# Moving the next chunk's first projections between the Q, K, V products and the attention rows

## What was changed

The loop over the chunks is cut into three functions: `emit_X1` (load, transpose, qk_in and v_in), `emit_X2` (Q, K, V) and `emit_Y` (scores to stores). The order in which they are emitted is X1(0), X2(0), and then for each c: X1(c+1), Y(c), X2(c+1). Within Y, the twelve score products of the four rows come first, followed by one Exp over all 96 columns, one reciprocal over 32 columns, and the twelve weights; the rows then start at the products with V. The row's later part is as before. Switches for debug output, off in both kernels, are dropped.

```diff
-    for c in range(N_ACH):
+    def emit_X1(c):
         xsrc = bass.AP(x_h.tensor, c * ACH * D, [[D, 128], [128 * D, 4], [1, D]])
         t_xl = dma("gpsimd", Xbf[:, :], xsrc, deps=take("Xbf"), sem=ld_X)
...
         qk_ev = proj_fm(qkwT, qkb_c, qk_in, aw[0], take("qk_in"))
         v_ev = proj_fm(vwT, vb_c, v_in, aw[1], take("v_in"))
+        return {"qk_ev": qk_ev, "v_ev": v_ev}
+
+    def emit_X2(c, st):
         qkv_ev = {}
...
+        return {"qkv_ev": qkv_ev}
+
+    def emit_Y(c, st):
+        qkv_ev = st["qkv_ev"]
+        s_last = None
+        for (i, jj, j) in pairs:
+            def fmul(v, s, i=i, j=j):
+                return v.tensor_tensor(Pb[:, :], Q[:, i * D:(i + 1) * D],
+                                       K[:, j * D:(j + 1) * D], OP.mult)
+            tm = vop(fmul, qkv_ev[("q", i)] + qkv_ev[("k", j)])
+            use("qw", tm)
+            use("kw", tm)
+
+            def fred(v, s, i=i, jj=jj):
+                src = bass.AP(Pb, 0, [[D, 128], [128, 8], [1, 128]])
+                return v.tensor_reduce(Sb[:, pcol(i, jj):pcol(i, jj) + 8], src,
+                                       AX.X, OP.add)
+            s_last = vop(fred, [tm])
+        t_exp = sop(lambda se, s: se.activation(Ebuf[:, :], Sb[:, :], AF.Exp,
+                                                scale=SCALE), [s_last])
+        d_last = None
         for i in range(4):
-            par = i % 2
-            a_tok = {}
-            for jj in range(3):
-                j = [jt for jt in range(4) if jt != i][jj]
-
-                def fmul(v, s, i=i, j=j):
...
-            t_exp = sop(lambda se, s, i=i: se.activation(
-                Ebuf[:, i * 24:(i + 1) * 24], Sb[:, i * 24:(i + 1) * 24],
-                AF.Exp, scale=SCALE), [P.last_tok["vector"]])
...
+            d_last = vop(f2)
+        t_rec = vop(lambda v, s: v.reciprocal(Rb[:, :], Db[:, :]), [d_last])
+        a_tok = {}
+        for (i, jj, j) in pairs:
+            def fa(v, s, i=i, jj=jj):
+                return v.tensor_tensor(Ab[:, pcol(i, jj):pcol(i, jj) + 8],
+                                       Ebuf[:, pcol(i, jj):pcol(i, jj) + 8],
+                                       Rb[:, i * 8:(i + 1) * 8], OP.mult)
+            a_tok[(i, jj)] = vop(fa, [t_rec])
+
+        for i in range(4):
+            par = i % 2
             obuf = ob[par]
...
             o_done_i = lastv
+            use("vw", o_done_i)
...
+
+    stX1 = emit_X1(0)
+    stX2 = emit_X2(0, stX1)
+    for c in range(N_ACH):
+        stX1n = emit_X1(c + 1) if c + 1 < N_ACH else None
+        emit_Y(c, stX2)
+        if stX1n is not None:
+            stX2 = emit_X2(c + 1, stX1n)
```

More of the change, by code:

```diff
@@ L303, in build_program @@
             bk = trb[0]
-            bname = "tr0"
-            bankdeps = [t_xl] + take(bname) + (CONST if c == 0 and i == 0 else [])
+            bankdeps = [t_xl] + take("tr0") + (CONST if c == 0 and i == 0 else [])
             ttr = None
@@ L321, in build_program @@
             xT_guard = []
-            use(bname, tev)
+            use("tr0", tev)
             xT_evacs.append(tev)
         use("Xbf", last_tr)
-        if DEBUG_TAPS and c == 0:
-            use("xT", dma("sync", dbg["dbg_xT"], xT[:, :], deps=xT_evacs,
-                          sem=st_dbgs["dbg_xT"]))
         def proj_fm(wsb, bcols, dst_sb, wtok, wr_guard):
@@ L368, in build_program @@
             for name, src_sb, wsb, brow, wtok, src_ev, banks in (
-                ("q", qk_in, wqT, bq_r, aw[2], qk_ev, (2, 3)),
-                ("k", qk_in, wkT, bk_r, aw[3], qk_ev, (4, 5)),
-                ("v", v_in, wvT, bv_r, aw[4], v_ev, (2, 3)),
+                ("q", qk_in, wqT, bq_r, aw[2], st["qk_ev"], (2, 3)),
+                ("k", qk_in, wkT, bk_r, aw[3], st["qk_ev"], (4, 5)),
+                ("v", v_in, wvT, bv_r, aw[4], st["v_ev"], (2, 3)),
             ):
@@ L404, in build_program @@
                 qkv_ev[(name, i)] = evs
[L406 to L412, removed]
-        for i in range(4):
-            par = i % 2
-            a_tok = {}
-            for jj in range(3):
-                j = [jt for jt in range(4) if jt != i][jj]
-                def fmul(v, s, i=i, j=j):
[L421 to L429, removed]
-            t_exp = sop(lambda se, s, i=i: se.activation(
-                Ebuf[:, i * 24:(i + 1) * 24], Sb[:, i * 24:(i + 1) * 24],
-                AF.Exp, scale=SCALE), [P.last_tok["vector"]])
+        return {"qkv_ev": qkv_ev}
[17 more added lines that the diff above has]
+        d_last = None
+        for i in range(4):
             def f1(v, s, i=i):
@@ L436, in f1 @@
                                        Ebuf[:, pcol(i, 0):pcol(i, 0) + 8],
-                                       Ebuf[:, pcol(i, 1):pcol(i, 1) + 8],
-                                       OP.add)
+                                       Ebuf[:, pcol(i, 1):pcol(i, 1) + 8], OP.add)
             vop(f1, [t_exp])
@@ L443, in f2 @@
                                        Db[:, i * 8:(i + 1) * 8],
[L444 to L454, removed]
+                                       Ebuf[:, pcol(i, 2):pcol(i, 2) + 8], OP.add)
+            d_last = vop(f2)
[9 more added lines that the diff above has]
+            par = i % 2
             obuf = ob[par]
@@ L475, in build_program @@
             o_done_i = lastv
-            if DEBUG_TAPS and c == 0 and i == 0:
-                use("ob0", dma("sync", dbg["dbg_o"], ob[0][:, :],
-                               deps=[o_done_i], sem=st_dbgs["dbg_o"]))
+            use("vw", o_done_i)
             t_obf = vop(lambda v, s, par=par: v.tensor_copy(obf[par][:, :],
@@ L482, in build_program @@
                         [o_done_i] + take(f"obf{par}"))
-            bname = "tr1"
             bk = trb[1]
-            tdeps = [t_obf] + take(bname)
+            tdeps = [t_obf] + take("tr1")
             ttr = None
@@ L497, in build_program @@
                        [ttr] + take(f"oT{par}"))
[L498 to L503, removed]
+            use("tr1", t_oT)
+            vt0 = c * ACH + i * 128
             t_xres = dma("sync", xres[par][:, :],
-                         bass.AP(x_h.tensor, vt0i * D, [[D, 128], [1, D]]),
+                         bass.AP(x_h.tensor, vt0 * D, [[D, 128], [1, D]]),
                          deps=take(f"xres{par}"), sem=ld_xr[par])
@@ L539, in build_program @@
                 xr_parts.append(tx)
-            if DEBUG_TAPS and c == 0 and i == 0:
-                use("xr0", dma("sync", dbg["dbg_xr"], xr[0][:, :],
-                               deps=xr_parts, sem=st_dbgs["dbg_xr"]))
             t_s = sop(lambda se, s, par=par: se.activation(
@@ L567, in build_program @@
                          [t_x1] + take(f"x1bf{par}"))
-            vt0 = c * ACH + i * 128
             t_sp1 = dma("sync", bass.AP(x1f_h.tensor, vt0 * D, [[D, 128], [1, D]]),
@@ L572, in build_program @@
             x1f_sp.append(t_sp1)
-            bname3 = "tr1"
             bk3 = trb[1]
-            tdeps = [t_x1bf] + take(bname3)
+            tdeps = [t_x1bf] + take("tr1")
             ttr = None
@@ L587, in build_program @@
                 x1ts[par][:, :], bk3[:, :]), [ttr])
-            use(bname3, t_xe)
+            use("tr1", t_xe)
             dst = bass.AP(x1t_h.tensor, vt0, [[T, 128], [128 * T, 8], [1, 128]])
```

## What the kernel has to compute

```python
qk_in = xb @ proj_qk_w.T + proj_qk_b
v_in = xb @ proj_v_w.T + proj_v_b
q = (qk_in @ wq.T + bq).reshape(a * b, SEG, H, hd)
k = (qk_in @ wk.T + bk).reshape(a * b, SEG, H, hd)
v = (v_in @ wv.T + bv).reshape(a * b, SEG, H, hd)
scores = jnp.einsum('nqhd,nkhd->nhqk', q * scale, k)
scores = jnp.where(diag[None, None], jnp.finfo(scores.dtype).min, scores)
attn = jax.nn.softmax(scores, axis=-1)
o = jnp.einsum('nhqk,nkhd->nqhd', attn, v).reshape(a * b, SEG, d)
o = o @ out_proj_w.T + out_proj_b
...
x = _layernorm(x + attention(x))
x = _layernorm(x + moe(x))     # 8 experts, silu(x W1) * (x W2) W3, combined by top-2 weights
```

## Where the time went without the edit

| | us |
|---|---|
| time before, median of 2 runs | 8307.82 (8102.47 to 8513.16) |
| time of the profiled execution | 8108.34 |
| its span, slowest core | 8106.8 |
| spans of the cores | 8069.0 to 8106.8 |
| TensorE busy with matmuls | 6346.4 (78%) |
| VectorE busy | 2026.8 (25%) |
| ScalarE busy | 1155.2 (14%) |
| first weight load of the expert layer issued | 2012.81 |

### One profiled run, no edit

How to read it: one execution, slowest core, us unless ns; L and a number is a source line. 1 busy time by engine, 2 the same in 40 slices (tenths; PEclk the granted TensorE clock), 3 DMA queues, 4 the chain that set the end, 5 groups by cost and what they waited for, 6 DMA issues and landing times.

```text
span 8106.8 us, 77193 instructions; the slowest of 8 cores (8069.0 to 8106.8 us)
## 1 busy us (share of the span) xinstructions
PE 6346.4 (78%) x29024; PEld 2822.8 (35%) x29024; DVE 2026.8 (25%) x3488; ACT 1155.2 (14%) x1869; POOL 317.4 (4%) x599
## 2 busy tenths in 40 slices
PE   4444555543699999949999996699999939999995
PEld 1211222211244444413444442244444414444442
DVE  0344333334222222222222222222222222222222
ACT  1111111111111111111111111111111111111111
POOL 0000000000000000000000000000000000000000
PEclk9667777766799999969999998799999969999997
DMA  4110111101333444423343343234433333333441
GB/s 77 31 31 22 26 27 25 27 26 34 73 63 63 87 75 76 81 73 68 74 78 68 63 91 90 60 63 77 85 73 73 81 78 67 74 73 63 86 76 55
DMA packets 145304, 512.77 MB, mean 63 GB/s; under 512 B 45693, under 2 KB 45822, under 8 KB 135978
## 3 DMA queue, kind: packets, MB, share of 16 engines
q0 software_dynamic: 88304, 423.82, 28.4%
q1 hardware_dynamic: 56634, 84.02, 3.5%
HBM read 889.49 MB, written 41.94 MB: 115 GB/s over the span
## 4 chain that ended last, share of the span: by engine, by line
PE 75%; DVE 11%; DMA 5%; ACT 3%; issue 3%; another core or an unknown queue 1%; DVEq 1%; SPq 0%; ACTq 0%; POOLq 0%
PE pm L841 22%; PE pm L776 21%; PE pm L801 21%; PE pb L381 4%; PE pb L339 3%; DMA w1f<-w1T 2%; DVE ob L472 2%; PE pb L515 2%; DMA x1g<-x1f 2%; DVE Pb L421 1%; DVE Sb L427 1%; DVE ob L469 1%; DVE hsb L811 1%; DVEq L117 1%
## 5 line engine op out<-in xcount | busy, mean ns | idle before, releaser
L776 PE MATMUL pm<-x1T,w1f 128*128 128x512 bf16 x8192 | 1867.1, 381 | 36.5 <-DMA w1f<-w1T 32.1
L841 PE MATMUL pm<-w3sb,hsb 128*128 128x512 bf16 x8192 | 1806.8, 384 | 64.7 <-DVE hsb L811 62.0
L801 PE MATMUL pm<-x1T,w2f 128*128 128x512 bf16 x8192 | 1851.6, 379 | 0.0
L811 DVE SCALAR_TENSOR_TENSOR hsb<-pm,b2c_s,su 128x512 bf16<-128x512 f32 x1024 | 768.9, 751 | 2836.0 <-PE pm L776 2510.2
L787 ACT ACTIVATE su<-pm,b1c_s 128x512 bf16<-128x512 f32 x1024 | 703.9, 687 | 4585.3 <-PE pm L776 4466.6
L841 PEld LDWEIGHTS pm<-w3sb,hsb 128*128 128x128 bf16 x8192 | 807.6, 99 | 1065.6 <-issue 125.9
L776 PEld LDWEIGHTS pm<-x1T,w1f 128*128 128x128 bf16 x8192 | 801.5, 98 | 1025.1 <-issue 79.5
L801 PEld LDWEIGHTS pm<-x1T,w2f 128*128 128x128 bf16 x8192 | 801.5, 98 | 966.6
L854 DVE SCALAR_TENSOR_TENSOR acc<-pm,comb,acc 128x512 f32<-128x512 f32 x512 | 384.4, 751 | 1460.1 <-PE pm L841 1452.0
L489 PE MATMUL trb<-idnb_s,obf 128*128 128x128 bf16 x256 | 32.4, 306 | 660.8 <-DVE obf L480 660.8
L673 PE MATMUL pm<-wgT_s_s,x1T 128*128 128x8 bf16 x256 | 11.4, 168 | 437.0 <-DVE gout L680 383.6
(11 more groups left out here) (94 smaller groups left out, 1934.2 us busy)
## 6 DMA issues: line engine op xcount, KB each, us to landing
w1f<-w1T POOLq DMA_DIRECT2D x256, 512.0 KB, 5.1
w2f<-w2T POOLq DMA_DIRECT2D x256, 512.0 KB, 7.1
w3sb<-w3T POOLq DMA_DIRECT2D x64, 2048.0 KB, 23.1
xres<-x SPq DMA_DIRECT2D x32, 512.0 KB, 5.6
x1f<-ob SPq DMA_DIRECT2D x32, 512.0 KB, 2.6
x1g<-x1f SPq DMA_DIRECT2D x32, 512.0 KB, 4.3
out<-outg SPq DMA_DIRECT2D x32, 512.0 KB, 2.9
Xbf<-x POOLq DMA_DIRECT2D x8, 1024.0 KB, 10.1
```

Source lines behind the costliest of these rows:

```text
L776: return t.matmul(gb[:, :], w1f[sl % 2][:, kt * 256 + off: kt * 256 + off + 128], x1T[:, kt * MCH + half * 512: kt * MCH + half * 512 + 51 ...
L801: return t.matmul(vb[:, :], w2f[sl % 2][:, kt * 256 + off: kt * 256 + off + 128], x1T[:, kt * MCH + half * 512: kt * MCH + half * 512 + 51 ...
L811: return v.scalar_tensor_tensor(hsb[:, f * MCH + half * 512: f * MCH + half * 512 + 512], vb[:, :], b2c[:, e * 16 + f: e * 16 + f + 1], su ...
L841: return t.matmul(bk[:, :], hsb[:, f * MCH + j * 128: f * MCH + j * 128 + 128], w3sb[:, f * D + half * 512: f * D + half * 512 + 512], sta ...
```

## Timing with the edit

New time over old: 0.9801, so faster.

| | before | after |
|---|---|---|
| all runs, median us | 8474.22 (10 runs, 8100.96 to 9344.03) | 8022.28 (11 runs, 7924.19 to 9122.6) |
| profiled execution, us | 8108.34 | 7926.75 |
| its span, slowest core | 8106.8 | 7924.9 |
| first weight load of the expert layer | 2012.81 | 1837.10 |
| one chunk of the attention stage | 239.8 | 215.2 |

The ratio of the times is 0.9801, with a 95% interval of 0.9732 to 0.9869: the kernel became faster by 1.3 to 2.7%, and whether it is more than 2% isn't settled. Some executions of either kernel are several per cent longer, with a lower granted TensorE clock on some cores; the ratio leaves them out, the medians don't. Of the 11 runs after, five lie between 7924.19 and 7926.59 us, and the ratio also takes in a sixth of 8022.28 us; the lowest three before lie between 8100.96 and 8106.71 us. The two profiled spans differ by 181.9 us, a ratio of 0.978.

What follows compares the result with a forecast made beforehand. The prediction took each attention chunk as one chain of about 240 us across engines, with the expert layer unchanged. Gains of 7 x 26.5 + 2.6 = 188 us took 8107 to about 7919 us, range 7870 to 7985.

Steps and rivals of the forecast that it cites:

- the starting value: Whole kernel: the forecast subtracts its 188 us from 8107 us to reach about 7919 us.
- The chance of 0.77: Whole kernel: faster by over 2%; against it 0.21 for within 2% and 0.02 for slower.
- The later rows: Attention chunk, rows 1 to 3: each loses 10.13 us of scores, Exp and softmax before V, 30.4 us in all.
- Nine scores hide: Attention chunk: nine scores after Q, K and V products, 23.9 us, hide behind the next chunk's projections of 39.7 us.
- The joint softmax and the Exp behind the evictions: Attention chunk: Exp waits behind projections' evictions; four-row softmax takes about 5.6 us, 3.9 more than row 0 paid.
- The slow start: Projections lose their slow start (first 64 matmuls 16.66 us); the Q, K and V products pick it up.
- The forecast's rival: Joint softmax, late Exp and cold Q, K, V restart take 5 us more per chunk: 7955 us; within 2%: 0.21.
- The last chunk: Last attention chunk: no next projections to hide behind, so its gain is 30.4 - 23.9 - 3.9 = 2.6 us.

## Looking back

### Why the prediction was right about the gain and wrong about the range

**What the change moved.** The forecast was that the nine scores left after the Q, K and V products would hide behind the next chunk's first projections (qk_in and v_in), 26.5 us for each of seven chunks, and 188 us in all. The profiled spans differ by 181.9 us (8106.8 to 7924.9), of which 175.7 in the attention stage, where a chunk went from 239.8 to 215.2 us. So the stage that the forecast was about gained 12 us less than the 188. That the whole came closer is luck: the other 6 us lie in the unchanged expert layer, whose length varies by more than that among the cores of one execution (6057 to 6094 us before).

**The main cause.** VectorE's score work of the later rows now runs while TensorE makes the next chunk's projections. Both halves of the change are needed for that. With the new order alone, scores still row by row, row 0's Exp stood on ScalarE behind the projections' evictions (the copies of finished products out of PSUM), VectorE idled for 40.63 us through the projections, and the attention stage ended 19 us later than before. With the joint scores alone, in the old order, it ended 25.6 us earlier. With both it ended 175.7 us earlier. Each engine works in the order listed here, so a free engine is of use only if work that is ready stands ahead of its next wait.

**Where the range failed.** The step that failed is the starting value. The sum went from 8107 us, the span of one execution, to 7919, and the range of 7870 to 7985 us was built around that. The table before showed a median of 8307.82 us from two runs of 8102.47 and 8513.16 us. The median of all runs after is 8022.28 us, above the range, because six of the eleven runs lie between 8022 and 9123 us. Five lie at 7924 to 7927 us, 5 to 8 us from the forecast. A forecast of a median needs the spread that the runs of before show, and mine gave it no room. The chance of 0.77 was for faster by over 2%; with an interval of 1.3 to 2.7% the runs leave open whether that came true.

**The later rows.** Rows 1 to 3 no longer do their scores, Exp and softmax ahead of V, and were to lose 10.13 us each for it, 30.4 us in all. They lost 29.83 us (116.41 to 86.58 us from row 0's to row 3's first product with V). Right.

**Nine scores hide.** 23.9 us of scores were set against 39.7 us of projections. The last score ended at 423.42 us and the softmax began at 439.69: hidden, with 16.27 us to spare. Right.

**The joint softmax and the Exp behind the evictions.** The forecast was 3.9 us more on row 0, from a softmax of the four rows that takes 5.6 us, a size for which it gave no working; that softmax took 5.95 us (439.69 to 445.64). From the start of the Exp to the first product with V it took 2.12 us before and 6.40 after, 4.3 more. Right in kind and nearly in size. The forecast took the place of the Exp as given, and that place holds more time than the term itself: with the Exp listed eight evictions earlier, VectorE's wait of 16.27 us for it fell to 2.45 and core 6 went from 7917.3 to 7822.7 us. The Trainium skill, page "TensorE: Matmul & The Clock Gate", section "Architectural detail: the array is 16× 32×32, not 1× 128×128", says of the queues that "ACT/DVE are strict FIFO". By that rule, an Exp whose scores are ready must still wait for the evictions listed ahead of it; the trace agrees, as it starts at 439.24 us, right behind the last one, with its scores ready since 423.42.

**The slow start.** The forecast was that the projections would hand their slow start to the Q, K and V products and so cost nothing. This term was mis-sized. The first sixteen products of Q did pick one up (5.33 us against 3.62, 1.7 more), but the projections kept nearly all of theirs: their first 64 products take 15.97 us, against 16.66 before and 13.98 for the next 64. A chunk now has two slow starts. The head of the projections won 0.9 us back (16.66 to 15.97, and the transposes' stretch 9.37 to 9.17), so the term came to 0.8 us where 0 was forecast. In the chunk read here, row 0's first product with V came 4.8 us later where 3.9 were forecast (0.8 for the slow starts and 0.4 more for the softmax, less 0.3 in small waits ahead of the Exp), and the later rows lost 0.6 us less than forecast. That makes a gain of 25.0 us in place of 26.5; the mean over the chunks is 24.7 (239.83 - 215.16). The forecast's rival was that the softmax, the Exp and this restart take 5 us more in a chunk than counted; in the mean chunk everything together took 1.8 more. The granted clock tells why the projections start slowly: it stood at 1.00 up to 401.90 us, was 0.62 in the next stretch and 0.50 from 403.86 us until 412 us, 3.5 us into the projections:

```profile
399.36:401.90 2.54, 0.62 (x9) 1.00 0.00 0
401.90:403.86 1.96, 0.63 (x8) 0.62 0.00 0
403.86:406.20 2.34, 1.02 (x9) 0.50 0.00 0
```

The view is the table of stretches for TensorE after the change: length, busy time, clock. In each of these stretches TensorE makes one group of eight transposes and then waits for its eviction. A clock of 0.50 is 1.2 GHz, the lower of two levels; 0.62 is a mean over both. The Trainium skill, page "TensorE: Matmul & The Clock Gate", section "HAM oscillation — how this bites in real kernels", describes a kernel in which TensorE waits some 3 to 5 us for a DMA behind each burst of matmuls, is throttled again and starts the next burst cold. The trace shows the same kind of restart behind shorter waits, of 1.93 and 1.32 us between groups of transposes. Shortening the waits was not enough: with the transposes on two PSUM banks the 64 products still took 15.85 us, and with the transposes spread within the Q, K and V stretch still 15.66 us, with a wait of 1.93 us for the last eviction left ahead of them.

**The last chunk.** Forecast 2.6 us. Seven chunks at 24.67 us make 172.7 of the 175.7 us in the attention stage; by subtraction 3.0 are left for the last chunk. It fits that with the joint scores in the old order, where no chunk has projections to hide behind, each chunk gained 3.1 us. Right.

### What to carry to other kernels

Before crediting an overlap, list for each engine what stands ahead of its next wait: reordering one engine's work brings nothing unless another engine has ready work listed there, and the order of the engine in the middle (here ScalarE, with the Exp behind sixteen evictions) decides how much. Look at every short stretch of small matmuls with evictions between them: what follows may start at half clock, even right behind a dense stretch. And give a forecast of a median the spread of the runs before, not the span of one execution.

### What the runs showed of the hardware

The granted clock fell from 1.00 to 0.50 within a few microseconds after dense work, in a stretch of transposes with waits of 1.93 and 1.32 us between groups, while waits of 1.36 us between V's products and the next tile's Q left it at 1.00 (from 359.50 to 400.00 us of the changed kernel it was 1.00 throughout). With the transposes spread over the Q, K and V stretch, the clock stayed at 1.00 behind a group with 0.81 us of waiting after it, and fell behind the one with 1.93 us. I had not expected so little idle time to matter right behind some 50 us of dense products.
